# Second attention of a four-stage network: order of exponentials, maxima, output copies and sums within a unit

### What is the reference?

```python
x = x + jnp.tanh(g_xattn[0]) * _L0_xattn_ref(ctx_768, _layernorm(x), mask, ...)   # first attention
x = x + jnp.tanh(g_ffn[0]) * _L0_ffn_ref(_layernorm(x), ...)                       # sign-weight FFN
x = x + jnp.tanh(g_xattn[1]) * _L1_xattn_ref(_layernorm(x), ctx_768, ...)          # second attention
x = x + jnp.tanh(g_ffn[1]) * _L1_ffn_ref(_layernorm(x), ...)                       # routed experts

def _L1_xattn_ref(hidden_states, encoder_hidden_states, Wq, Wk, Wv, Wo, bo):       # 16 heads of 64
    q = hidden_states @ Wq          # (2, 512, 256) -> (2, 512, 1024)
    k = encoder_hidden_states @ Wk  # (2, 1024, 192) -> (2, 1024, 1024)
    v = encoder_hidden_states @ Wv
    ...
    scores = jnp.einsum('bhsd,bhkd->bhsk', q, k) * scale
    probs = jax.nn.softmax(scores, axis=-1)
    out = jnp.einsum('bhsk,bhkd->bhsd', probs, v)
    return out.transpose(0, 2, 1, 3).reshape(B, S, H * Dh) @ Wo + bo
```

### Which lines change?

For the second attention alone (layer 1), TensorE issues the scores of unit u+2 before the turn of unit u instead of after it. ScalarE issues the exponential of unit u+1 before the copies of unit u instead of after them. VectorE finds the maximum of unit u+2 in step u where it found that of u+1, and takes the output sum ahead of the maximum in even steps; the output copy already leads the even steps on ScalarE, and now stands before the exponential as well. The fillers, the projections of the next pass and their evacuations, move one step earlier on all three engines. The first attention keeps its order.

```diff
--- before.py
+++ after.py
@@ -636,18 +636,20 @@
                         scores(L, C, u, n)
             first(pe, "x_att", 2 * C - 1)
             for u in range(UNITS + 2):
+                if L.layer == 1 and u + 2 == UNITS // 2:
+                    pe.wait_ge(s["k_lo"], 4 * (C - 1))
+                if L.layer == 1 and u + 2 < UNITS:
+                    scores(L, C, u + 2, 0)
+                    scores(L, C, u + 2, 1)
                 if u < UNITS:
                     for g_ in range(L.ng):
                         turn(u, g_)
                 if L.layer == 0 and u + 2 == UNITS // 2:
                     pe.wait_ge(s["qk0_lo"], 8 * b + 8)
                     pe.wait_ge(s["qk0_lo_pool"], 8 * b + 8)
-                if L.layer == 1 and u + 2 == UNITS // 2:
-                    pe.wait_ge(s["k_lo"], 4 * (C - 1))
                 if u + 2 < UNITS:
-                    scores(L, C, u + 2, 0)
-                    if L.layer == 1:
-                        scores(L, C, u + 2, 1)
+                    if L.layer == 0:
+                        scores(L, C, u + 2, 0)
                 elif filler:
                     filler(u)
                 if u == 2:
@@ -855,12 +857,12 @@
 
                 def next_projections(u):
 
-                    if u < UNITS - 1 or u > UNITS:
+                    if u < UNITS - 2 or u > UNITS - 1:
                         return
-                    if u == UNITS - 1 and b == 1:
+                    if u == UNITS - 2 and b == 1:
                         pe.wait_ge(s["w1q_split"], g_ + 2)
-                    pe.wait_ge(s["expd"], UNITS * C + u)
-                    project(1 - b, J1, range(2) if u == UNITS - 1 else range(2, 4))
+                    pe.wait_ge(s["expd"], UNITS * C + u + 1)
+                    project(1 - b, J1, range(2) if u == UNITS - 2 else range(2, 4))
 
                 attention(L1, b, C, next_projections if nxt else None)
                 if nxt:
@@ -1015,6 +1017,8 @@
             for u in range(UNITS + 3):
                 if u >= 4 and u % 2 == 0:
                     out_copy(u // 2 - 2)
+                if L.layer == 1 and u + 1 < UNITS:
+                    exp(L, C, u + 1)
                 if u < UNITS:
                     for g_ in range(L.ng):
                         G = G0 + L.ng * u + g_
@@ -1023,7 +1027,7 @@
                             first(act, "pv_done", K0 + u // 2 - 1)
                         a_(L.pt[0][:, (u // 2) % 2, 4 * g_:4 * g_ + 4, (u % 2) * P:(u % 2) * P + P],
                            L.turn(u, g_).rearrange("p (t n) -> p t n", t=4), ACT.Copy).then_inc(s["p_hi"], 1)
-                if u + 1 < UNITS:
+                if L.layer == 0 and u + 1 < UNITS:
                     exp(L, C, u + 1)
                 if filler:
                     filler(u)
@@ -1156,7 +1160,7 @@
                 J1 = 28 * g_ + 14 * (b + 1)
 
                 def next_projections(u):
-                    project_hi(C + 1, J1, {UNITS: range(2), UNITS + 1: range(2, 4)}.get(u, ()))
+                    project_hi(C + 1, J1, {UNITS - 1: range(2), UNITS: range(2, 4)}.get(u, ()))
 
                 def next_norm(u):
                     if u == 2:
@@ -1311,12 +1315,14 @@
                         last = v.tensor_copy(dst, src.unsqueeze(3).to_broadcast([P, 2, 2, DH]))
                     inc(last, "rspread")
 
-            if L.layer == 0:
-                maximum(L, C, 0)
+            ahead = 1 + L.layer
+            maximum(L, C, L.layer)
             for u in range(UNITS + 3):
-                if u + 1 < UNITS:
-                    maximum(L, C, u + 1)
-                if u >= 4 and u % 2 == 0:
+                if L.layer == 1 and u >= 4 and u % 2 == 0:
+                    out_sum(u // 2 - 2)
+                if u + ahead < UNITS:
+                    maximum(L, C, u + ahead)
+                if L.layer == 0 and u >= 4 and u % 2 == 0:
                     out_sum(u // 2 - 2)
                 if u < UNITS:
                     split(u)
@@ -1518,7 +1524,7 @@
                 J1 = 28 * g_ + 14 * (b + 1)
 
                 def next_projections(u):
-                    project_lo(J1, {UNITS: range(2), UNITS + 1: range(2, 4)}.get(u, ()))
+                    project_lo(J1, {UNITS - 1: range(2), UNITS: range(2, 4)}.get(u, ()))
 
                 def next_norm(u):
```

### What does the profiler show before the change?

One profiled execution on the slowest core, in us unless ns is written; L12 is line 12 of the kernel. 1 busy time (PEld: TensorE's weight loads), 2 busy tenths in 40 slices (PEclk: granted clock), 3 DMA queues, 4 the chain that ended last, 5 costly groups with the idle time before them and its releaser, 6 DMA issues. The chain is left out here.

```text
span 1256.4 us, 20142 instructions
## 1 busy us (share of the span) xinstructions
PE 1096.7 (87%) x6824; PEld 954.4 (76%) x6824; DVE 898.7 (72%) x1517; ACT 680.0 (54%) x1237; POOL 279.0 (22%) x280
## 2 busy tenths in 40 slices
PE   1869986996599789898989989899998988999998
PEld 1758876886488568787878878788887876888887
DVE  6689848998733677786878777887878755555555
ACT  3567755773211467675766767676867622222222
POOL 5050005003511310303030110403020023344432
PEclk9889998999799989999999999999999979999999
DMA  4000000003101000001000010000000003344332
GB/s 149 1 5 1 1 1 1 1 1 111 28 16 39 1 1 1 2 1 37 2 1 1 2 36 2 1 1 14 14 1 1 1 26 100 99 117 117 106 100 78
DMA packets 18045, 38.18 MB, mean 30 GB/s; under 512 B 3776, under 2 KB 10048, under 8 KB 17440
## 3 DMA queue, kind: packets, MB, share of 16 engines
q1 hardware_dynamic: 17952, 37.01, 10.1%
HBM read 35.76 MB, written 1.25 MB: 29 GB/s over the span
## 5 line engine op out<-in xcount | busy, mean ns | idle before, releaser
L270 PE MATMUL PS<-R 128*128 128x512 f32 (+2 forms) x2728 | 642.4, 380 | 60.1 <-DVE R L1337 14.2
L270 PEld LDWEIGHTS PS<-R 128*128 128x128 f32 x2728 | 461.2, 198 | 137.7 <-issue 32.8
L1291 DVE TENSOR_TENSOR R<-PS,R 128x512 fp32r<-128x512 f32 x352 | 225.4, 685 | 62.7 <-ACT R L1024 57.4
L1024 ACT ACTIVATE R<-PS 128x512 fp32r<-128x512 f32 x352 | 190.0, 596 | 147.2 <-PE PS L610 147.2
L610 PE MATMUL PS<-eye,FA 128*128 128x128 f32 x1408 | 189.2, 280 | 41.0 <-ACT FA L1000 31.6
L610 PEld LDWEIGHTS PS<-eye,FA 128*128 128x128 f32 x1408 | 155.5, 142 | 75.1 <-issue 26.0
L621 PEld LDWEIGHTS PS<-R 128*128 128x128 f32 x1408 | 186.1, 189 | 26.5 <-issue 11.8
L621 PE MATMUL PS<-R 128*128 128x256 f32 x1408 | 193.4, 283 | 8.7 <-DVE FB L1299 8.4
L1000 ACT ACTIVATE FA<-PS,nmax 128x1024 f32<-128x1024 f32 (+1 forms) x160 | 193.1, 1207 | 3.8 <-DVE nmax L1280 3.7
L1280 DVE TENSOR_REDUCE nmax<-PS 128x1 f32<-128x1024 f32 x128 | 155.4, 1214 | 5.8 <-issue 4.7
L424 POOL TENSOR_SCALAR R<-R 64x512 fp32r<-64x512 f32 x40 | 26.1, 654 | 437.9 <-ACT R L1141 378.0
(11 more groups left out here) (159 smaller groups left out, 1037.0 us busy)
## 6 DMA issues: line engine op xcount, KB each, us to landing
FB<-comb SPq DMA_DIRECT2D x48, 256.0 KB, 3.8
wst<-we_in SPq DMA_DIRECT2D x26, 384.0 KB, 4.0
wst<-w_in SPq DMA_DIRECT2D x4, 1024.0 KB, 5.7
wst<-w_in SPq DMA_DIRECT2D x3, 512.0 KB, 6.5
x<-x_in SPq DMA_DIRECT2D x2, 512.0 KB, 5.7
FB<-ctxT_in SPq DMA_DIRECT2D x2, 512.0 KB, 4.1
FB<-k_in SPq DMA_DIRECT2D x8, 128.0 KB, 2.5
FB<-ctxT_in SPq DMA_DIRECT2D x4, 256.0 KB, 4.0
```

The source lines that it names most:

```text
L270: last = mm(out, a, b, start=(n == 0), stop=(n == len(passes) - 1), skip_group_check=skip)
L1024: a_(L.pt[0][:, (u // 2) % 2, 4 * g_:4 * g_ + 4, (u % 2) * P:(u % 2) * P + P], L.turn(u, g_).rearrange("p (t n) -> p t n", t=4), ACT.Copy) ...
L1291: inc(v.tensor_tensor(lo, turned, hi.bitcast(F32), ALU.subtract), "p_lo")
```

### What were the times without the change?

| | before |
|---|---|
| time, median of 3 runs | 1258.67 us (1255.44 to 1260.61) |
| profiled execution: its time, its span | 1258.23 us, 1256.4 us |
| TensorE busy (PE) | 1096.7 us, 87% |
| VectorE busy (DVE) | 898.7 us, 72% |
| ScalarE busy (ACT) | 680.0 us, 54% |
| GpSimd busy (POOL) | 279.0 us, 22% |

### What was predicted before the run?

The prediction took a ScalarE-TensorE loop of 3.00 us a unit as the bound, then the engines' own sums at 2.8 to 2.85. Units 20 us plus pass ends 8 made 28 us: 1230 us, 1212 to 1250 in 8 of 10 cases.

### Did it help?

New time over old: 0.990, so faster.

The changed kernel takes 1245.22 us (median of 4 runs, 1244.20 to 1246.95) against 1259.17 us of before (1255.44 to 1260.61, by now four runs). The ratio is 0.990, with a 95% interval of 0.988 to 0.992: 14 us faster, where 1230 us and 29 us less had been forecast. The profiled execution has a span of 1245.1 us against 1256.4.

The account below looks back on a forecast made before the run.

Parts of the forecast that it names:

- A closed loop through ScalarE and TensorE sets the pace: Second attention: turn, copies, exponential, next turn make 0.69 + 0.97 + 1.34 = 3.00 us a unit; exponential first, it no longer binds.
- What is left is 2.8 to 2.85 us a unit: Second attention's units, then set by the engines' own sums: 0.17 us saved by 15 steps by 8 passes, 20 us.
- ScalarE idles 3.07 us at the end of a pass: End of each pass: next projections start a unit earlier, winning 1 us of ScalarE's idle time per pass, 8 us more.
- the delay of the output copy and sum: End of a pass: evacuations delay what the last products wait for, so only 1 us of 3.07 is counted.
- The strongest way to the other side: Second attention: turn waits for subtractions behind a later maximum, 3.1 us a unit; tail delayed 1 us; 1279 us; slower 0.07.

### Why was the prediction right in part and wrong in part?

The kernel became 14 us faster (1259.17 to 1245.22), where 29 us had been forecast. The main cause of the gain is the unit of the second attention, one head and 128 queries, which fell from 3.00 to 2.75 us. The main cause of the missing half is the end of each pass, where the earlier projections were expected to save 1 us and instead left TensorE waiting 1.87 us.

- **"A closed loop through ScalarE and TensorE sets the pace, and an exponential ahead of the copies opens it."** Right. Before, turn to copies, copies to exponential and exponential to the next turn added up to the 3.00 us; the second unit of a pass, which has no product yet, took 3.00 us as well, with TensorE waiting 0.98 for the exponential, so it was not TensorE's own work that set the pace. With ScalarE's exponential alone put back behind the copies, the unit took 3.91 us and the kernel 1375.36 us (one run), since the loop closes again with the scores in it.
- **"What is left is 2.8 to 2.85 us a unit, 0.17 by 15 steps by 8 passes, 20 us."** The product held, its factors did not, so that it agrees is in part luck. The unit came to 2.75, because 2.84 us of TensorE's busy time a unit were read as a floor. They were an average over a window that also held the start of a pass; in nine steady units before, TensorE was busy for 2.96 us a unit (26.65 / 9), and it later needed 2.753 (27.53 / 10). The Trainium skill ("Perfetto Trace Analysis", Identifying the Most-Contended Engine) says that matmul busy time is not a good measure of how close one is to roofline, the chip's limit, and to use MFU (the share of the peak matmul rate) and the busy share of the weight load instead. The trace agrees: with TensorE busy for 99% of those nine units, 0.25 us a unit could still be won, and the weight load's share went from 86% to 92%. Against the shorter unit, only the 11 intervals of a pass between its third and fourteenth turn run at about the new pace. They saved 19.1 us in all.
- **"ScalarE idles 3.07 us at the end of a pass; 1 us of it is won by earlier projections, 8 us in all."** This is the step that failed. The transitions between passes, from the fourteenth turn of one to the third of the next, became 7.6 us longer in all, and 0.45 to 0.58 us each where TensorE's clock was the same before and after; 8 expected to be won and 7.6 lost make up the gap between 1230 and 1245. The prediction named the delay of the output copy and sum but let ScalarE's idle time outweigh it. That idle time was not on the path: ScalarE waited for TensorE, which was working. After the change 2.90 us of it stood a step earlier, and in the fastest kernel of all ScalarE idled 3.12 us at the old place again. What counted was that the second pair of projections used to stand on TensorE between the product of step 15 and that of step 16 and covered the chain product, output copy, sum, next product. Moved ahead, it left TensorE idle for 1.86 to 1.97 us in each transition, of which other waits that went away gave a part back. With the evacuations alone put back, 0.93 us of it stayed and the time hardly changed (1244.25 us). With projections and evacuations put back, the wait was gone, a transition at the same granted clock 0.8 to 1.0 us shorter, and the kernel took 1235.06 us, 0.983 of before instead of 0.990. The earlier projections alone, in the old order, made it slower, 1.0096 of before. The forecast also had no term for TensorE's clock. In the profiled execution about half of the 7.6 us goes with it: the clock fell to its lower level in five transitions instead of two, at some 1.3 us each, in three of the five right after that wait.
- **"The strongest way to the other side: with no slack, the turn waits for subtractions behind a later maximum, 3.1 us a unit."** It did not come, but the slack is as small as feared: with the output sum behind the maximum instead of ahead of it, a pair of units took 6.68 us instead of 5.51 and the kernel 1292.31 us, slower than before. So the gain needs this part of the change as well.

Not tried: early projections for the first pair alone, with the second left between the products, which the traces suggest as a way to fill the wait before the last turn (0.57 us) without opening the one between the products. The exponential moved alone, without the scores and maxima, was not run either; how the gain divides between them stays open.

### What carries over to other kernels?

When engines run in order, write down for each the list of one step, and add up every loop that returns to the same operation a unit later: the longest one, or an engine's own work where that is longer, is the unit's time (here 3.00 us before, 3.91 with the exponential put back), and a maximum, a copy or a sum put in another place changes which loop that is. Before moving filler work earlier to fill an engine's idle time, look for what it covers where it stands: ScalarE's 3 us of idle time, in which it waited for a busy TensorE, were worth nothing here, while the filler between two dependent products hid a whole chain. Judge filler and steady order as two changes, since each can hide what the other costs, and compare stretches at the same granted clock, since a fall of it can look like a cost of the order.

### What did the runs show of the hardware?

Before the change, the first six passes ran at 3.00 us a unit and the last two, outside of the program's loop, mostly at 2.93. The operations took the same time; the hops, from an operation of one engine to the one of the next engine that waits for it, were shorter. In the fourth pass the exponential's start and the next turn's lie 1.34 us apart (704.43 to 705.77), in the seventh 1.26, as this timeline of the kernel before shows.

```profile
879.83 1.12 ACT L1000 ACTIVATE FA<-PS,nmax 128x1024 f32<-128x1024 f32 x1
...
881.09 1.09 PE L610 MATMUL PS<-eye,FA 128*128 128x128 f32 x8 [0.91 <-ACT FA L1000]
```

In the loop the waits compare with values that a register holds, outside with constants; that this is the reason was not tested. In the changed kernel, where no such hop is on the path, the passes inside the loop and the seventh take nearly the same: 30.50 to 30.63 and 30.42 us for eleven units.

TensorE's clock fell to its lower level right behind a wait of 1.86 to 1.97 us at the end of a pass, 0.5 to 1.5 us after work began again, but not each time: in 3 of 7 transitions of the changed kernel, in 1 of 7 with the projections alone moved, in 3 of 7 with the output sum behind the maximum and in 3 of 7 with the exponential behind the copies. In the three kernels where TensorE does not wait there, or 0.93 to 1.02 us, it did so in none of 21. What decides it each time is not shown. While it was low, ten projections in the changed kernel's fifth transition took 3.47 us, where ten at the full clock took 2.46 in the fourth.
